# Local attention in six layers: the sums of squares of q without GpSimd's fold

**Profile.** How to read it: one execution, slowest core, us unless ns; L and a number is a source line. 1 busy time by engine, 2 the same in 40 slices (tenths; PEclk the granted TensorE clock), 3 DMA queues, 4 the chain that set the end, 5 groups by cost and what they waited for, 6 DMA issues and landing times. The chain is left out here.

```text
span 1631.0 us, 54281 instructions
## 1 busy us (share of the span) xinstructions
PE 1542.5 (95%) x19898; PEld 887.6 (54%) x19898; DVE 1352.3 (83%) x2555; ACT 1185.8 (73%) x1865; POOL 1372.1 (84%) x1130
## 2 busy tenths in 40 slices
PE   7689999999999999999999999999999999999986
PEld 6345555555555555555555555555555555555552
DVE  5688888888888888888888888888888888888853
ACT  2478768778778787787787787787877877877840
POOL 7799989889889898898898898898988988988820
PEclk9899999999999999999999999999999999999998
DMA  4023233233323233332323332232432323332230
GB/s 144 19 40 78 60 65 55 53 56 76 81 57 62 40 56 72 82 71 42 58 52 71 75 73 53 45 63 52 85 69 57 58 42 56 77 79 51 50 70 28
DMA packets 230720, 100.93 MB, mean 62 GB/s; under 512 B 164606, under 2 KB 203644, under 8 KB 230652
## 3 DMA queue, kind: packets, MB, share of 16 engines
q1 hardware_dynamic: 230652, 100.03, 31.0%
HBM read 19.23 MB, written 2.10 MB: 13 GB/s over the span
## 5 line engine op out<-in xcount | busy, mean ns | idle before, releaser
L1157 POOL TENSOR_TENSOR t<-t 128x1024 f32<-128x1024 f32 x192 | 454.3, 2366 | 12.4 <-DVE t L978 12.3
L652 PE MATMUL px<-wqkv,xstage 128*128 (+1 forms) x768 | 405.0, 622 | 34.1 <-DVE t L978 31.7
L1164 POOL TENSOR_TENSOR qkr<-t,rn 128x1024 f32<-128x1024 f32 x192 | 362.2, 1902 | 85.7 <-PE px L666 68.4
L963 DVE TENSOR_TENSOR t<-px,tab 128x512 f32<-128x512 f32 x384 | 263.6, 686 | 128.2 <-ACT sq L498 67.5
L498 ACT ACTIVATE sq<-px 128x512 f32<-128x512 f32 x384 | 227.1, 592 | 117.9 <-PE px L652 112.5
L978 DVE TENSOR_TENSOR t<-px,tab 128x512 f32<-128x512 f32 x384 | 261.7, 681 | 0.6
L1150 POOL TENSOR_TENSOR sq<-sq 128x512 f32<-128x512 f32 x192 | 245.0, 1276 | 14.4 <-ACT sq L498 14.3
L652 PEld LDWEIGHTS px<-wqkv,xstage 128*128 128x128 f32 x768 | 127.9, 190 | 204.1 <-issue 119.5
L666 PE MATMUL px<-ident,qkr 128*128 128x128 f32 x1536 | 220.0, 281 | 14.8 <-DVE t L978 7.1
L490 ACT COPY oT<-po 128x512 f32<-128x512 f32 x192 | 113.9, 594 | 155.8 <-PE po L712 155.8
L1185 POOL TENSOR_TENSOR ex<-ex,rsum 128x1024 f32<-128x1024 f32 x96 | 183.1, 1907 | 50.3 <-DVE rsum L989 50.3
(11 more groups left out here) (127 smaller groups left out, 2199.9 us busy)
## 6 DMA issues: line engine op xcount, KB each, us to landing
pT<-pown SPq DMA_DIRECT2D x384, 64.0 KB
pT<-pbef SPq DMA_DIRECT2D x288, 64.0 KB
pE<-pbef SPq DMA_DIRECT2D x72, 256.0 KB, 4.0
wqkv<-in_L_ffn_Wqkv_dram SPq DMA_DIRECT2D x36, 256.0 KB, 3.0
vE<-vb SPq DMA_DIRECT2D x72, 128.0 KB, 2.7
xstage<-xst SPq DMA_DIRECT2D x96, 64.0 KB, 2.2
wo<-in_L_ffn_Wo_dram SPq DMA_DIRECT2D x6, 512.0 KB, 4.5
out_dram<-wqkv SPq DMA_DIRECT2D x8, 256.0 KB, 2.3
```

The lines of the kernel that those rows point to most:

```text
L652: pe.matmul(X[c % 2][:, :], xstage[:, p.u, :], w, start=True, stop=True).then_inc(qk_done, 1)
L963: dve.tensor_tensor(t1[:, r.u % 2, cs].rearrange("p (h d) -> p h d", d=DH), src, tb[:, c // 2, :].unsqueeze(1).to_broadcast([P, HP, DH]), ...
L1157: pool.tensor_tensor(t1[:, n.u % 2, ks], t1[:, n.u % 2, ks], t2[:, ks], ALU.add)\
L1164: pool.tensor_tensor(qkr[:, k * INNER:(k + 1) * INNER].rearrange("p (a d) -> p a d", d=DH), t1[:, n.u % 2, k * INNER:(k + 1) * INNER].rear ...
```

**Starting point.**

| | before |
|---|---|
| median of 3 runs | 1631.97 us (1629.62 to 1632.93) |
| the profiled execution, its span | 1633.14 us, 1631.0 us |
| TensorE matmuls busy | 1542.5 us, 95% of the span |
| GpSimd busy | 1372.1 us, 84% |
| VectorE busy | 1352.3 us, 83% |
| ScalarE busy | 1185.8 us, 73% |
| `fold_squares` (L1150, GpSimd, 192 times) | 245.0 us, 1276 ns each |
| `probabilities` (L1185, GpSimd, 96 times) | 183.1 us, 1907 ns each |
| rotary sum (L1157, GpSimd, 192 times) | 454.3 us, 2366 ns each |
| `over_norm` (L1164, GpSimd, 192 times) | 362.2 us, 1902 ns each |
| granted TensorE clock | 0.988 of full |

**Reference program.**

```python
DIM = 128; DEPTH = 6; HEADS = 16; DIM_HEAD = 64; WINDOW = 32; INNER = 1024

def l2norm(t):
    return t / jnp.maximum(jnp.linalg.norm(t, axis=-1, keepdims=True), 1e-12)

def attn_layer(x, Wqkv, qs, ksc, Wo):
    qkv = x @ Wqkv
    q, k, v = jnp.split(qkv, 3, -1)
    q, k, v = (sh(q), sh(k), sh(v))          # heads of 64
    q = l2norm(q) * qs
    k = l2norm(k) * ksc
    q = q * cos * scale + rotate_half(q) * sin * scale
    k = k * cos * inv + rotate_half(k) * sin * inv
    out = local_attention(q, k, v)           # windows of 32, softmax over 64
    return out @ Wo                          # x = attn_layer(shift_tokens(x)) + x

def ffn_layer(x, g, bln, W1, b1, W2, b2):    # x = ffn_layer(shift_tokens(x)) + x
    hg = layernorm(x, g, bln) @ W1 + b1
    a, gate = jnp.split(hg, 2, -1)
    return a * jax.nn.gelu(gate, approximate=False) @ W2 + b2
```

**Patch.** GpSimd no longer folds the squares of q. VectorE sums all 64 squares of a head for q, straight from what ScalarE wrote, and still the 32 folded ones for k. The semaphore `folded` now counts one fold a tile, and the sum for q waits for ScalarE's second square.

```diff
                 def sum_squares(r, k):
                     rp = r.u % 2
-                    wait(dve, folded, r, 2, k + 1)
+                    if k == 0:
+                        wait(dve, squared, r, 4, 2)
+                    else:
+                        wait(dve, folded, r, 1, 1)
+                    held = DH if k == 0 else HALF
                     dve.tensor_reduce(ss[:, rp, k * H:(k + 1) * H, 0],
-                                      sq[:, k * INNER:(k + 1) * INNER].rearrange("p (h d) -> p h d", d=DH)[:, :, 0:HALF],
+                                      sq[:, k * INNER:(k + 1) * INNER].rearrange("p (h d) -> p h d", d=DH)[:, :, 0:held],
                                       AX.X, ALU.add).then_inc(ss_set, 1)
...
                 do(at, 2, over_norm, 1)
                 do(at, 1, add_parts, 1)
-                do(at, 0, fold_squares, 0)
                 do(at, 0, add_parts, 0)
                 do(at, 4, probabilities)
```

**Estimate beforehand.** TensorE was taken to set the pace, with only its waits for VectorE's rotary products to win. Per round -0.5 + 0.34 us, times 24, gave -4 us, from 1632 to 1628 us, range 1615 to 1643 us.

**Effect.** Faster: a run takes 0.71% less time than it did.

The kernel after takes 1619.91 us (1618.65 to 1623.37), the one before 1632.27 us (1629.62 to 1633.99), six runs each. The ratio is 0.9929, with an interval of 0.9916 to 0.9942: 0.7% or 12 us faster.

A forecast was written before the change was run, and what follows sets the result against it.

The forecast's parts named there:

- That TensorE sets the pace and at most its waits for VectorE's rotary products are to be won: Steady state: TensorE waited 9.6 us in 600 us for VectorE's rotary products; more than this 1.6% can hardly be won.
- That GpSimd comes 0.5 us earlier in one step of a round, and TensorE's wait there goes: At the 829 us wait: without the fold GpSimd comes some 0.5 us earlier and TensorE's 0.5 us go, each round.
- That VectorE's longer sum falls mostly into its idle time: VectorE's reduction grows from 0.67 to 1.22 us, 53 us over 96 tiles, most of it falling into idle time.
- the 1.63 us of waiting for GpSimd's normalised q and k: VectorE's wait in one case, said to hold the longer sum in the step at 829 us.
- That the longer sum would delay the other step of the round by 0.34 us: At the 815 us wait: statistics, variance, GpSimd's power and second normalisation come 0.34 us later; TensorE waits that much more.
- The strongest way to the other side: Freed GpSimd only waits for VectorE's sums and reciprocals; 0.34 to 0.55 us a round remain, 10 us, making 1642 us.
- Two readings of the trace: Sums of exponents recur at 801.4 and 864.9 us; VectorE waited 24.0 us for squares before a tile's first rotary product.

**Why the prediction was right in direction and three times too small.**

The forecast was 1628 us, 4 us less than before, and it gave a faster kernel a chance of only 0.42; 12 us less were measured.

The main cause: once in a round of four tiles GpSimd works with no pause over 0.2 us from the fold of q, over the rotary sum of q, the probabilities, the fold of k and the four small steps of the norms, to the end of the second normalisation, and VectorE's first rotary product, and with it TensorE's third projection, hang on that end. Without the fold of q that end comes 0.61 us earlier, measured from TensorE's third projection of the step before (11.94 us behind it in place of 12.55). TensorE's 0.52 us of waiting go, the round shrinks from 63.47 to 62.91 us, and 24 rounds give the 12 us (1632.27 to 1619.91 us, ratio 0.9929, 0.9916 to 0.9942). The stretch before and after (start, duration, what, idle time before it and what ended it):

```profile
816.35 1.29 POOL L1150 TENSOR_TENSOR sq<-sq 128x512 f32<-128x512 f32 x1
817.59 2.38 POOL L1157 TENSOR_TENSOR t<-t 128x1024 f32<-128x1024 f32 x1
...
824.40 3.77 POOL L1164 TENSOR_TENSOR qkr<-t,rn 128x1024 f32<-128x1024 f32 x2 [0.16 <-POOL rn L1181]
```

```profile
813.20 2.36 POOL L1161 TENSOR_TENSOR t<-t 128x1024 f32<-128x1024 f32 x1 [0.45 <-DVE t L982]
...
820.16 3.76 POOL L1168 TENSOR_TENSOR qkr<-t,rn 128x1024 f32<-128x1024 f32 x2 [0.16 <-POOL rn L1185]
...
822.81 1.26 ACT L498 ACTIVATE sq<-px 128x512 f32<-128x512 f32 x2
...
824.13 0.69 DVE L967 TENSOR_TENSOR t<-px,tab 128x512 f32<-128x512 f32 x1 [1.09 <-ACT sq L498]
```

The fold took 1.29 us and only 0.61 us came back, mostly because GpSimd now stands 0.45 us for VectorE's products ahead of the rotary sum and 0.12 us for the reciprocals ahead of the probabilities. The last line puts VectorE's wait down to ScalarE's squares. But VectorE's first product needs only the first of the two squares, and in the trace that one was done by 823.40 us, and it starts 0.21 us behind the end of GpSimd's normalisation (823.92), as it did before (828.17 to 828.37). So VectorE still waits for GpSimd there; it is only early enough that TensorE does not wait.

That it is GpSimd's time was shown by putting an addition of the same size, on which nothing depends, in the fold's place, with VectorE's sum left as it is after the change: the kernel took 1633.67 us, 1.000 of the kernel before.

Point by point:

- **That TensorE sets the pace and at most its waits for VectorE's rotary products are to be won** held. It is busy for 1542 us before and after. Of 19 such waits in 600 us 10 are left, and the idle time before its projections fell from 34.1 to 23.2 us, as much as the span.
- **That GpSimd comes 0.5 us earlier in one step of a round, and TensorE's wait there goes** held to a tenth of a us. The probabilities started 0.67 us behind their reciprocals before and 0.08 us after, and the distance between the two third projections fell from 14.10 to 13.55 us.
- **That VectorE's longer sum falls mostly into its idle time** held. With the sum cut to 32 squares again (and half of q's squares left out of the norm) the kernel took 1618.55 us, 1.4 us less than with all 64, and its round is 62.88 us in place of 62.91; 51 us of work cost about 1 us. The kernel with the addition in the fold's place has the longer sum too, and took no longer than the kernel before. But it was not the 1.63 us of waiting for GpSimd's normalised q and k that held the sum in the step of this gain. VectorE came to that wait no later than before, 11.06 us behind TensorE's third projection of the step before in place of 11.12, as the 0.43 us for which it had waited for the probabilities were gone.
- **That the longer sum would delay the other step of the round by 0.34 us** was wrong, and it is the term that made the forecast too small: 24 x 0.34 = 8 us of cost that did not come, so that -4 us became -12. The reasoning took the delay of the statistics (0.55 us less their 0.21 us of waiting) and passed it on to the variance, GpSimd's power and its second normalisation. The first link is there, with 0.23 us; measured from the start of GpSimd's first normalisation, the epsilon instruction starts at 0.90 us in the kernel before and at 1.13 us after. But it ends at 1.93 us in the one and 1.92 us in the other, just behind the normalisation's 1.90. These are the timeline's rows (start, duration, what, idle time before it), first of the kernel before, then of the one after:

```profile
809.07 1.90 POOL L1164 TENSOR_TENSOR qkr<-t,rn 128x1024 f32<-128x1024 f32 x1 [3.03 <-PE px L666]
...
809.97 1.03 DVE L1028 TENSOR_SCALAR ve<-mv 128x4 f32<-128x4 f32 x1
...
811.18 1.02 POOL L1192 TENSOR_TENSOR rstd<-ve,mhalf 128x4 f32<-128x4 f32 x1 [0.20 <-DVE ve L1028]
```

```profile
805.43 1.90 POOL L1168 TENSOR_TENSOR qkr<-t,rn 128x1024 f32<-128x1024 f32 x1 [3.02 <-PE px L666]
...
806.56 0.79 DVE L1032 TENSOR_SCALAR ve<-mv 128x4 f32<-128x4 f32 x1
...
807.53 1.02 POOL L1196 TENSOR_TENSOR rstd<-ve,mhalf 128x4 f32<-128x4 f32 x1 [0.21 <-DVE ve L1032]
```

The 0.20 us that GpSimd waited for the variance looked like a sign that VectorE was the late one. It was not. VectorE's instruction of 4 elements a partition stood until GpSimd's normalisation was over, and GpSimd's order puts the power behind that normalisation in any case. With epsilon added by a reduction instead, this instruction took 0.16 us beside the running normalisation, the power followed at once, and TensorE's wait fell from 0.50 to 0.27 us (1616.92 us, where the intervals still leave open that the whole kernel gained nothing by it). So of the 1.03 us of the instruction before, some 0.87 us were room, hidden in its duration, and the 0.23 us that the statistics came later went into it.

The rows on the two forms agree with the Trainium skill. Its page "SBUF — State Buffer" (section "SBUF: two separate sides") says that VectorE and GpSimd take their shared pair of ports as an exclusive lock for a whole instruction, whichever starts first, when (among other cases) VectorE's runs in a mode with two ports. "Advanced Engine Details and Errata" (section "VectorE Performance Modes") lists such a mode for tensor_scalar with input and output in SBUF, and none for tensor_reduce. The trace has 0.80 and 1.03 us for the first form and 0.16 us for the second; that the ports are what is waited for no row here shows by itself.

- **The strongest way to the other side**, that GpSimd once freed would only wait for VectorE's reciprocals (1642 us), fell, though its premise was largely true: of 116 us of work that GpSimd lost, 105 us became waiting. After the change the probabilities do start right behind the reciprocals, but that is already 0.59 us earlier in the step that counts, and that was enough to end TensorE's wait.
- **Two readings of the trace** were loose, without harm to the sum. The rows at 801.4 and 864.9 us that give the round are the reciprocals of the sums of exponents, not the sums. And VectorE's 24.0 us of waiting for squares do not all lie before the first product of a tile: 0.28 us of them, at 819.52 us, stand before the fourth.

A rival reading, that the fold hurt by its place ahead of the rotary sum and the probabilities, fell as well. With both folds kept and that of q moved behind the probabilities the kernel took 1650.14 us, 1.0104 of the kernel before (1.0078 to 1.0129): in a stretch without pauses all work counts, and there the whole fold lay inside it, where 0.42 us of it had run beside VectorE's products before.

Open stays the exact price of the longer sum (about 1 us by the medians and the rounds), and how much of the gain would have come from a fold left out for k as well, which was not tried.

**What to carry to other kernels.**

Find the stretch in which an engine works without a pause up to a wait of the bottleneck; what is taken out of it comes off that wait, up to the wait's length and less what the stretch then waits for others (here 1.29 us of work gave 0.61 us), and work moved to an engine that stands waiting for the same event costs little. Before a delay is passed on along a chain, look at each link for room: a tiny instruction that takes a microsecond can be a wait in disguise, and a wait "for" it says only that it ended last, not that its engine was late. A wait that an experiment brings back may show on another instruction of the bottleneck; compare the distance between two fixed instructions, not the wait's label.

**What the runs showed of the hardware.**

A tensor-scalar addition on VectorE of 128x4 elements, SBUF to SBUF, took 1.03 us when it started 0.90 us behind GpSimd's 1.90 us operation, and 0.79 us when it started 1.13 us behind it. It ended within 0.03 us of the end of that operation both times. The same sum as a reduction took 0.16 us beside the same GpSimd operation. VectorE's reductions of 1024 elements a partition were not lengthened beside GpSimd's additions: in the kernel after one took 1.22 us at 802.77 us, with GpSimd idle, and one 1.21 us at 813.04 us, beside GpSimd's rotary sum.
